# Four graph layers over one adjacency matrix: identity of the last stage added to the loaded blocks, two-column row picks, weighing in pairs of pieces

## What was changed

Three edits. In NORMED the scaling on GpSimd and the turned addition on TensorE go; GpSimd adds a 128x128 identity to the two diagonal blocks of each of the four diagonal pieces of a panel, in `raw` once they are loaded, and ScalarE waits for that before it rounds these pieces; the finish steps of the last stage move up, and ScalarE's panels of NORMED are written out instead of looped. A pick that took 8 matmuls of one column takes 4 of two columns, and the hyperbolic denominator goes to a spare PSUM bank. In HYPER pieces are weighed only ahead of even products, two together (four at a panel's start).

```diff
--- before.py
+++ after.py
@@ -209,6 +209,10 @@
         def tiles(t, p):
             return t[:, bass.ds(p * KT, KT), :]
 
+        def diagonal(p, q):
+
+            return q // PER_X == place(NORMED, p)
+
         def place(s, p):
 
             return p * -1 + (PANELS - 1) if s in BACKWARD else p
@@ -366,18 +370,13 @@
             pool.memset(g_parts[:, 2 * N // P:].bitcast(F32), 0.0).then_inc(flag("g_padded"), 1)
             pool.sem_inc(g_used, TOP)
 
-            def finish(s, p, q):
-                if s == NORMED and q == 1:
-
-                    pool.wait_ge(xr_in, 16 * xr_count(NORMED, p))
-                    pool.wait_ge(flag("normed_acc"), 1 + p)
-                    pool.tensor_tensor(rows(t1[:, :]), rows(xr[:, :]), bc(part(s_col, place(s, p), KT)), ALU.mult)\
-                        .then_inc(flag("normed_sx"), 1)
-
-            def panel(s, p, done, dp):
-                for q in range(PIECES):
-                    for step in ends_with(s, done, q):
-                        finish(done, dp, step)
+            def add_identity(p, q):
+
+                slot = slot_of(NORMED, q)
+                pool.wait_ge(loaded[slot], slot_use(NORMED, p, q))
+                for j in range(JT):
+                    block = raw[:, slot, j, (q % PER_X * JT + j) * P:(q % PER_X * JT + j + 1) * P]
+                    pool.tensor_tensor(block, block, ident[:, :], ALU.add).then_inc(flag("identity_added"), 1)
 
 
             pool.wait_ge(flag("z_low"), PANELS)
@@ -409,12 +408,10 @@
                                    b02_bc[:, :].unsqueeze(1).to_broadcast([P, KT, D]), ALU.add)\
                     .then_inc(flag("knn_xb"), 1)
 
-            for s in range(GCN1, NORMED + 1):
-                panel(s, 0, s - 1, 3)
-                with pool.Fori(1, PANELS) as p:
-                    panel(s, p, s, p - 1)
-            for q in range(PIECES):
-                finish(NORMED, 3, q)
+            for p in range(PANELS):
+                for q in range(PIECES):
+                    if diagonal(p, q):
+                        add_identity(p, q)
 
 
         @block.scalar
@@ -435,6 +432,8 @@
 
                     act.wait_ge(flag("searched"), 2 + N // P - (q < HI // 2))
 
+                if s == NORMED and diagonal(p, q):
+                    act.wait_ge(flag("identity_added"), JT * (PER_X * p + q % PER_X + 1))
                 act.wait_ge(raw_free, consumed(s, p, q) - HI)
                 act.activation(high[:, q % HI], raw[:, slot_of(s, q)], ACT.Copy).then_inc(hi_ready, 1)
 
@@ -594,12 +593,12 @@
                         rounded_x(s, p)
 
                 if s == NORMED:
-                    if q == 4:
-                        act.wait_ge(flag("normed_acc"), 1 + p + 1)
+                    if q == 1:
+                        act.wait_ge(raw_free, consumed(s, p, PIECES - 1))
                         read_acc(p)
-                    if q == 8:
+                    if q == 5:
                         root(s, p)
-                    if q == 9:
+                    if q == 6:
                         store_x(s, p)
 
             def root(s, p):
@@ -666,10 +665,13 @@
             panel(KNN, 0, NEAR, 3)
             with act.Fori(1, PANELS) as p:
                 panel(KNN, p, KNN, p - 1)
-            for s in range(GCN1, NORMED + 1):
+            for s in range(GCN1, NORMED):
                 panel(s, 0, s - 1, 3)
                 with act.Fori(1, PANELS) as p:
                     panel(s, p, s, p - 1)
+            panel(NORMED, 0, HYPER, 3)
+            for p in range(1, PANELS):
+                panel(NORMED, p, NORMED, p - 1)
             for q in range(PIECES):
                 finish(NORMED, 3, q)
 
@@ -688,7 +690,7 @@
             dve.sem_inc(flag("searched"), 2)
 
             dve.sem_inc(acc_free, 2)
-            for which in (xr_used, *(flag(n) for n in ("normed_acc", "hyper_den", "den_rows_up"))):
+            for which in (xr_used, *(flag(n) for n in ("hyper_den", "den_rows_up"))):
                 dve.sem_inc(which, 1)
             for which in (rows_stored, *x_stored.values()):
                 dve.sem_inc(which, 16)
@@ -946,7 +948,7 @@
                     if q == 4:
                         hyp.begin(p)
 
-                        den = acc(p, 0, KT)
+                        den = ps[:, SPARE:SPARE + KT]
                         dve.wait_ge(flag("hyper_den"), 1 + p + 1)
                         hyp.link(TS(c[:, 2, :], den, TINY, None, ALU.max), TS(c[:, 3, :], den, -TINY, None, ALU.min),
                                  TS(c[:, 4, :], den, 0.0, None, ALU.is_ge))
@@ -1003,15 +1005,16 @@
                         rest_of_x(s, p, t0)
 
                 if s == NORMED:
-                    if q == 7:
+                    if q == 4:
                         dve.wait_ge(flag("normed_rows"), p + 1)
+                        dve.wait_ge(xr_in, 16 * xr_count(s, p))
                         ch = ln[s]
                         ch.begin(p)
                         ch.link(TT(rows(t1[:, :]), rows(e0), bc(part(s_col, place(s, p), KT)), ALU.mult))
                         ch.link(TT(t1[:, :], t1[:, :], xr[:, :], ALU.add))
                         dve.sem_inc(xr_used, 1)
                         variances(s, p, t1)
-                    if q == 8:
+                    if q == 5:
                         normalise(s, p, t1)
 
             def panel(s, p, done, dp):
@@ -1103,6 +1106,13 @@
                                   start=i == 0, stop=i == len(srcs) - 1)
                 last.then_inc(flag(name), 1)
 
+            def pick_rows(name, src, columns):
+
+                for k in range(BANK // P):
+                    last = mm(ps[:, SPARE + k:SPARE + KT:BANK // P], src[:, k * P:(k + 1) * P], columns[:, :],
+                              start=True, stop=True)
+                last.then_inc(flag(name), 1)
+
             def add_turned(name, p, src):
 
                 for k in range(KT):
@@ -1140,7 +1150,7 @@
 
             def product(s, p, q):
 
-                b, slot, stays = BUF[s], slot_of(s, q), s in (KNN, NORMED)
+                b, slot, stays = BUF[s], slot_of(s, q), s == KNN
                 if q == 0:
 
                     pe.wait_ge(acc_free, evictions(s, p) - 2)
@@ -1236,18 +1246,12 @@
                         turned("hyper_rows", e0, t0)
 
                         pe.wait_ge(flag("den_rows_up"), 1 + p + 1)
-                        for k in range(KT):
-                            i, at = divmod(k * P, BANK)
-                            last = mm(acc(p, k, 1), t1[:, at:at + P], pick[:, i:i + 1], start=True, stop=True)
-                        last.then_inc(flag("hyper_den"), 1)
+                        pick_rows("hyper_den", t1, pick)
                     if q == 6:
 
                         pe.wait_ge(flag("hyper_norm"), p + 1)
                 if s == NORMED:
-                    if q == 2:
-                        pe.wait_ge(flag("normed_sx"), p + 1)
-                        add_turned("normed_acc", p, t1)
-                    if q == 6:
+                    if q == 3:
                         pe.wait_ge(acc_free, evictions(s, p))
                         by_tiles("normed_rows", e0, t0, w["w3"])
 
@@ -1256,7 +1260,7 @@
                     for step in ends_with(s, done, q):
                         finish(done, dp, step)
                     if s == HYPER:
-                        for ahead in range(0 if q == 0 else AHEAD, AHEAD + 1):
+                        for ahead in range(0 if q == 0 else AHEAD, AHEAD + 2) if q % 2 == 0 else ():
                             if q + ahead < PIECES and (q + ahead < PIECES - PER_X or not is_first(p)):
                                 weigh_piece(p, q + ahead)
                     product(s, p, q)
@@ -1291,11 +1295,7 @@
                 if p > 0:
 
                     pe.wait_ge(flag("d_bc_up"), CH * p)
-                for k in range(KT):
-                    i, at = divmod(k * P, BANK)
-                    last = mm(ps[:, SPARE + k:SPARE + k + 1], sum_rows[:, at:at + P], pick_sums[:, i:i + 1],
-                              start=True, stop=True)
-                last.then_inc(flag("sums_read"), 1)
+                pick_rows("sums_read", sum_rows, pick_sums)
 
             def used_piece(p, t):
```

## What the kernel has to compute

```python
# x: 4096 x 128, adj: 4096 x 4096, float32
x = _layernorm(x + L0(x, adj))                 # smoothing, 4 nearest rows, second smoothing
x = _layernorm(x + L1(x, adj))                 # two relu(adj @ (h W) + b)
# L2, hyperbolic: gamma has one number per row of x
nominator = A_hat @ (gamma * XW)
denominator = _clamp_abs(A_hat @ (gamma - 1.0))
...
# L3, normed:
a_tilde = adj + jnp.eye(N, dtype=adj.dtype)
d_inv_sqrt = jax.lax.rsqrt(jnp.sum(adj, axis=1) + EPS)
adj_norm = d_inv_sqrt[:, None] * a_tilde * d_inv_sqrt[None, :]
return adj_norm @ (x @ weight)
```

## Baseline

| | before |
|---|---|
| median of 3 runs | 1846.41 us (1844.31 to 1848.64) |
| profiled execution | 1845.4 us, span 1843.6 us |
| busy: PE, DVE, ACT, POOL | 88%, 77%, 53%, 13% |
| granted TensorE clock, 1500 to 1600 us (HYPER) and 1600 to 1700 us | 1.00, 0.98 |
| PE busy, DMA rate, 1500 to 1600 us | 98%, 251 GB/s |
| VectorE `low` subtraction, mean: 1365 to 1618 us, 1618 to 1844 us | 2288 ns, 2400 ns |
| GpSimd scaling of x (L374), x4 | mean 4567 ns |
| starts of the same product in two panels of NORMED, in the chain of waits | 1711.34 and 1762.68 us |
| last product's last group starts, output store issued | 1826.55, 1840.56 us |

### Its profile

One profiled execution on the slowest core, in us unless ns is written; L12 is line 12 of the kernel. 1 busy time (PEld: TensorE's weight loads), 2 busy tenths in 40 slices (PEclk: granted clock), 3 DMA queues, 4 the chain that ended last, 5 costly groups with the idle time before them and its releaser, 6 DMA issues.

```text
span 1843.6 us, 21145 instructions
## 1 busy us (share of the span) xinstructions
PE 1621.5 (88%) x7360; PEld 1191.4 (65%) x7360; DVE 1420.2 (77%) x1365; ACT 975.2 (53%) x719; POOL 247.9 (13%) x226
## 2 busy tenths in 40 slices
PE   5779999798889859678779999999998999999996
PEld 0256667576667647567667888877755666577775
DVE  0369777589999998688759775799955877979887
ACT  0335556344444437355336765787745666656663
POOL 0000000000000007788860000000000000000110
PEclk9799999899989879898889999999999999999999
DMA  9977777400000009797587997999765777589992
GB/s 386 387 299 272 262 274 295 160 1 11 12 12 23 11 34 361 266 360 280 210 300 294 358 362 273 358 348 340 263 244 212 259 264 276 183 317 343 344 360 103
DMA packets 72534, 447.90 MB, mean 243 GB/s; under 512 B 9632, under 2 KB 14624, under 8 KB 21792
## 3 DMA queue, kind: packets, MB, share of 16 engines
q1 hardware_dynamic: 57024, 415.26, 59.9%
q10 hardware_dynamic: 11360, 23.53, 3.5%
q0 software_dynamic: 4096, 8.40, 1.4%
HBM read 436.67 MB, written 10.49 MB: 243 GB/s over the span
## 4 chain that ended last, share of the span: by engine, by line
PE 40%; DVE 23%; issue 12%; POOL 11%; ACT 4%; DMA 2%; DVEq 0%; ACTq 0%; POOLq 0%; SPq 0%; PEld 0%
PE ps L1156 17%; POOL gathered L402 9%; PE ps L1164 9%; DVE top_v L1047 8%; DVE top_i L1049 4%; PE ps L1120 4%; DVE low L731 4%; PE ps L1180 4%; PE ps L1185 2%; ACT high L439 2%; DVE low L711 2%; ACT high L448 1%; PE ps L1090 1%; DMA raw<-at 1%; DMA xr<-x_after 1%
## 5 line engine op out<-in xcount | busy, mean ns | idle before, releaser
L731 DVE TENSOR_TENSOR low<-raw,high 128x2048 fp32r<-128x2048 f32 x304 | 691.4, 2311 | 174.6 <-ACT high L439 115.2
L439 ACT ACTIVATE high<-raw 128x2048 fp32r<-128x2048 f32 x304 | 570.2, 1909 | 112.5 <-PE ps L1164 97.9
L1156 PE MATMUL ps<-high,xh 128*128 128x512 f32 x1280 | 411.7, 403 | 16.9 <-ACT high L439 13.7
L1156 PE MATMUL ps<-high,xl 128*128 128x512 f32 x1280 | 399.8, 394 | 0.0
L1164 PE MATMUL ps<-low,xh 128*128 128x512 f32 x1280 | 351.8, 397 | 49.3 <-DVE low L731 49.0
L1164 PEld LDWEIGHTS ps<-low,xh 128*128 128x128 f32 x1280 | 240.4, 190 | 115.3 <-DVE low L731 63.0
L1156 PEld LDWEIGHTS ps<-high,xh 128*128 128x128 f32 x1280 | 237.6, 191 | 110.0 <-issue 51.3
L1156 PEld LDWEIGHTS ps<-high,xl 128*128 128x128 f32 x1280 | 243.8, 190 | 52.9
L402 POOL DMA_INDIRECT gathered<-scaled_rows,ids x128 | 186.3, 1455 | 51.2 <-issue 38.7
L711 DVE TENSOR_TENSOR low<-raw,high 128x2048 fp32r<-128x2048 f32 x64 | 144.1, 2287 | 61.8 <-ACT high L448 60.7
L656 ACT ACTIVATE scores<-ps 128x1024 f32<-128x1024 f32 x128 | 122.2, 1027 | 124.6 <-DVE top_i L1049 92.5
(11 more groups left out here) (186 smaller groups left out, 1358.9 us busy)
## 6 DMA issues: line engine op xcount, KB each, us to landing
raw<-at SPq DMA_DIRECT2D x396, 1024.0 KB, 5.4
xr<-x_in ACTq DMA_DIRECT2D x12, 512.0 KB, 6.9
x_after<-t ACTq DMA_DIRECT2D x12, 512.0 KB, 6.1
xr<-x_after ACTq DMA_DIRECT2D x12, 512.0 KB, 6.0
scaled_rows<-t ACTq DMA_DIRECT2D x4, 512.0 KB, 3.2
gathered<-scaled_rows,ids POOLq DMA_INDIRECT x128, 6.1
out<-t ACTq DMA_DIRECT2D x4, 512.0 KB, 4.5
w_sb<-w ACTq DMA_DIRECT2D x6, 64.0 KB, 9.4
```

Source lines behind the costliest of these rows:

```text
L439: act.activation(high[:, q % HI], raw[:, slot_of(s, q)], ACT.Copy).then_inc(hi_ready, 1)
L731: TT(low[:, slot], raw[:, slot], high[:, q % HI].bitcast(F32), ALU.subtract).then_inc(lo_ready, 1)
L1156: mm(acc(p, i * BANK, BANK), x_part[:, at_tile + j, :], chunk(high[:, q % HI, j], i), start=(q, j) == (0, 0) and x_part is xh[b], stop=False)
```

## Forecast, written ahead of the run

TensorE was taken to bound HYPER, with VectorE nearly as loaded in the last stage; 8.6 + 3.7 + 1 + 12.6 = 26 us off 1846.4, 2 taken back, gave 1822 us, range 1813 to 1834.

## Measured

Change in run time: -1.2%.

| | before | after |
|---|---|---|
| median | 1845.79 us (1844.31 to 1848.64) | 1824.01 us (1819.79 to 1824.93) |
| ratio to before, 95% interval | | 0.9876 (0.9855 to 0.9896) |
| span of the profiled execution | 1843.6 us | 1823.1 us |

The account below looks back on a forecast made before the run.

Parts of the forecast that it names:

- Pairing: In HYPER, weighing in pairs removes 7 groups in each of three panels and 5 in the first: 26 x 0.33 = 8.6 us.
- Picks in HYPER: Half the matmuls should halve the 1.84 us pick; four stand in HYPER's finish on TensorE's path: 3.7 us.
- Picks in SUMS: The four picks in SUMS lie beside loads and VectorE's work, so only 1 us was counted for them.
- The last stage: In NORMED, 8.0 us of turned addition, 2.6 us of waiting for GpSimd and 2 us of waits for `low`: 12.6 us.
- The 2 us from TensorE's waits for the low parts: In NORMED, only 2 of 11.9 us of waiting for `low` counted as gained, since VectorE needs nearly as much as TensorE.
- GpSimd slows VectorE about as much as before: GpSimd's 32 small additions replace four long ones and may slow VectorE about as before (2400 ns against 2288 ns).
- The wait for the identity should be hidden: Loads run up to 8 pieces ahead and rounding 4, so the wait for the identity should be hidden.
- The strongest way to the other side: GpSimd's additions held behind VectorE's subtractions delay rounding at 16 diagonal pieces: 74 us lost, or 37, ending at 1857 us.
- The 2 us taken back for shifted waits: From the summed gain of 26 us, 2 us were taken back for shifted waits.

## Looking back

### Why the prediction was right, and where its terms were off

The forecast was 1822 us (1813 to 1834); the kernel took 1824.01 us against 1845.79, ratio 0.9876 (0.9855 to 0.9896). The main cause of the 21.8 us is that TensorE, which bounds both last stages (HYPER and NORMED), has less of its own work between the products, and no longer waits for GpSimd's scaling in NORMED. Fewer switches to the weighing of the raw pieces and half the pick matmuls took 11.2 us out of HYPER (278.70 to 267.50 us in the profiled executions), and the removal of the turned addition, with the fourth pick, took 8.5 us out of NORMED and the tail (222.9 to 214.4). Each edit also paid alone: pairing the weighings gave a ratio of 0.9963, the two-column picks 0.9986 (with an interval that nearly reaches 1), and the identity added by GpSimd in place of the turned addition 0.9953. In the profiles the pairs and the picks alone took 8.7 and 2.65 us out of HYPER, together what the whole change took.

**Pairing, forecast 8.6 us: right, the last tenths by luck.** The step was that a group of weighings has a price of its own beside the 0.90 us of each piece, read from a single (1.22 us) and a trio (3.01 us). With the pairing alone HYPER fell by 8.7 us in the profile, and the medians by 7.4. Pairs cut 2.12 us from a panel for 7 groups, and groups of four 2.98 us for 10, so the price was 0.30 us in the later panels, where 0.33 was forecast. At 0.30 the 26 groups come to 7.8 us. The rest lies in HYPER's first panel, 2.26 us shorter for 5 groups; between two kernels with the old weighing and the old picks the same panel differed by 1.0 us (78.27 and 79.30), so this rest says little.

**Picks in HYPER, forecast 3.7 us: right.** With the picks alone each later HYPER panel was 0.88 us shorter (66.85 to 65.97 us), HYPER 2.65 us and the stage behind 0.82 us. The pick itself went from 1.84 to 0.95 us: here its time went with the number of matmuls (8 to 4), and the second column cost nothing that shows.

**Picks in SUMS, the first stage, forecast 1 us: not shown.** VectorE's searches behind that stage ran 4.0 us earlier in the profile after than before, which looked like a gain. At the same search, kernels with the same code up to there lay between 395.76 and 399.71 us, and kernels with the old picks between 397.06 and 399.74. The start of the HYPER stage shows no gain either. The spread between executions is larger than the term.

**The last stage, forecast 12.6 us: right in kind, 5 us too large.** This is the step that failed. The profile after shows 8.5 us from HYPER's last readout to the end, of which the pick is 0.9, so 7.6 are left; with the identity edit alone it was 9.3. The sum had three parts and a silent fourth. The turned addition and TensorE's wait for GpSimd, 8.0 + 2.6 = 10.6 us, did come off: with GpSimd's additions of the identity left out of the changed kernel, NORMED is 208.77 - 0.88 - 197.59 = 10.3 us shorter than before, the pick's 0.88 us apart. The 2 us from TensorE's waits for the low parts (the pieces that VectorE subtracts) did not: these waits were 11.9 us before, 12.3 after, 12.0 with the identity edit alone, 10.9 without any additions, and 10.9 also with only the weighing changed, so the differences are no more than the spread. The forecast itself had VectorE nearly as loaded as TensorE. That was a reason to count none of it: in no run did the wait shrink because TensorE had less to do. Of the 12.3 us, 5.7 lie in the stage's first panel, where VectorE still works off HYPER's last finish (5.8 before), and 2.1 to 2.3 in each later panel (2.1 before). Moving the normalisation two pieces further back, so that VectorE's finish steps come in two parts, took about 1 us off each of the last two panels (47.1 instead of 48.0 us), while the whole kernel took 1822.93 us, no different from 1824.01; what holds the rest of the wait stays open. The fourth part is the cost of the additions, counted at nothing: they cost 2.6 us between the profiles of the changed kernel with and without them, of which 1.9 is one panel with a stretch at a granted clock of 0.87, and 1.0 us against the profile of the identity edit alone. The medians, 1824.01 and 1823.16 us, show no difference. By the first of these comparisons, 2 us of waits not gained, 2.6 of additions and 0.3 of the turned addition make up the 5.

**"GpSimd slows VectorE about as much as before": smaller than that.** VectorE's subtraction in NORMED took 2400 ns on the mean before, beside GpSimd's four long scalings, 2326 ns beside the 32 additions and 2287 ns with no GpSimd work. The Trainium skill, "SBUF — State Buffer", section "Who interferes with whom", says that a VectorE instruction with two SBUF inputs contends with a GpSimd instruction that reads SBUF, through a shared read interface. The trace agrees: beside the additions subtractions grow by 39 ns on the mean, and one addition took from 452 to 2641 ns, a difference of 2.2 us, near the 2.29 us of one subtraction.

**"The wait for the identity should be hidden": nearly.** ScalarE waited once for 1.7 us in the whole stage (3.3 us with the identity edit alone), and leaving the additions out moved the median from 1824.01 to 1823.16 us, less than can be told. The strongest way to the other side, both additions of a piece held behind subtractions and 37 to 74 us lost, did not occur: single additions were held, but of 42.0 us of additions only those 1.7 us reached ScalarE's rounding.

**The 2 us taken back for shifted waits** have no row of their own. By the profiled executions HYPER and the four late picks gave 12.1 us of the 12.3 counted (11.2 and 0.9), the last stage 7.6 of 12.6, and what lies ahead of HYPER 0.8, which is not told from nothing, as that point lay between 1339.89 and 1344.73 us in the eight kernels: 20.5 us of span against a sum of 26. The 2 us covered part of what the last stage lacked, without having named it, and that the median came within 2 us of the forecast owes something to them.

### What to carry to other kernels

Where one engine bounds a stage, compare a single interposed group with a longer one in the chain of waits: the difference gives the price of a piece, the rest is the price of the group, and that times the number of groups removed was good to 0.2 us in a panel of 66.85 us here. Count only the engine's own work and the waits for what is removed; a wait for another engine that is nearly as full stayed between 10.5 and 12.3 us here, whatever was changed. Before a difference of a few microseconds in an early stage is put down to an edit, look at the same point in other kernels whose code is the same up to there.

### What the runs showed of the hardware

- A group of weighings (fp32 matmuls with weight blocks of 128x32) between the fp32r products costs 0.30 us of TensorE beyond its pieces: a panel lost 2.12 us with 7 groups fewer, in pairs, and 2.98 us with 10 fewer, in fours.
- In the profile after, the granted clock was 0.96 and 0.87 in two stretches of 10 us around a wait of 1.79 us, and the panel took 1.9 us longer than in the kernel without additions, where the wait was 1.59 us and the clock stayed at 1.00. With the identity edit alone the clock stayed at 1.00 around a wait of 1.80 us. With groups of four weighings in the kernel before, TensorE waited 4.68 us for GpSimd, and the turned addition behind it took 3.78 us instead of 1.95, in a stretch of 10 us at a granted clock of 0.66. The Trainium skill, "TensorE: Matmul & The Clock Gate", section "What's actually happening", has two states, 1.2 and 2.4 GHz; 3.78 against 1.95 us agrees with the lower one. A stretch's 0.87 or 0.66 would then be a mean over time at both.
- Two additions of 128x128 fp32 blocks on GpSimd took 0.87 us at 1672 us, most of it while VectorE was idle (0.55 us), and 5.17 us at 1683 us beside VectorE's subtractions. Single ones took from 452 to 2641 ns.
